# A Perceiver layer on one core: the first loads in halves, the second key block in a score bank, the next chunk's context in the ordinary buffer, sums of weights ahead of the queries

## The edit

Wk and the first context are loaded in halves, in turn, and each half has a semaphore of its own; ScalarE and VectorE split the first half of the context right behind the first part of Wk. The second key block is written to half of the score bank `sc0`, and runs ahead of the first value block; within the first block four matmuls of zeros stand between its halves. The second chunk's context goes into the ordinary buffer `raw`, as soon as the first context is split (`x0_ready` at 4), and the wait of the sigmoids on `x_ready`, needed for the old place, is gone. On VectorE all sums of Wv, and two of the rests, stand ahead of the rest of the queries, and the rest of key block 2 stands ahead of the last two rests and of the first combinations.

```diff
@@ -148,7 +148,7 @@
             return ap.rearrange("p a b -> p (a b)").rearrange("p (k n) -> p k n", k=KE)
 
         wk_raw, wv_raw = as_rows(probs[:, 0, 0:2, :]), as_rows(probs[:, 0, 2:4, :])
-        wq_raw = raw1 = as_rows(probs[:, 1, 2:4, :])
+        wq_raw = as_rows(probs[:, 1, 2:4, :])
         x_sb = probs[:, 1, 0, :].rearrange("p (a n) -> p a n", a=LT)
         xn = probs[:, 1, 1, :].rearrange("p (a n) -> p a n", a=LT)
         spare = kst_f32[:, 1, :, :, :, :].rearrange("p i j r n -> p (i j r n)")
@@ -166,12 +166,13 @@
         vp = stack.enter_context(nc.psum_tensor("vp", [P, E], F32))
         acc = stack.enter_context(nc.psum_tensor("acc", [P, G, L], F32))
         k2, v2 = (p[:].rearrange("p (r n) -> p r n", r=2) for p in (kp, vp))
+        k0 = (k2, sc[0][:, 0:CH].rearrange("p (r n) -> p r n", r=2), k2, k2)
 
         x_loaded, wq_loaded, wo_loaded = sem("x_loaded"), sem("wq_loaded"), sem("wox_loaded")
-        wk_loaded, wv_loaded, ctx_loaded = sem("wk_loaded"), sem("wv_loaded"), sem("ctx_loaded")
+        wv_loaded, ctx_loaded = sem("wv_loaded"), sem("ctx_loaded")
+        wk_loaded, ctx0_loaded = [sem(f"wk_loaded{i}") for i in range(2)], [sem(f"ctx0_loaded{i}") for i in range(2)]
         ident_zero, const_ready, chain = sem("ident_zero"), sem("const_ready"), sem("dve_chain")
         var_ready, sd_ready, xn_ready = sem("var_ready"), sem("sd_ready"), sem("xn_ready")
-        ctx1_loaded = sem("ctx1_loaded")
         xnT_made, xnT_ready, q_made = sem("xnT_made"), sem("xnT_ready"), sem("q_made")
         one_ready, zeros_ready = sem("one_ready"), sem("zeros_ready")
         xn1_ready, xn1T_made, xn1T_ready = sem("xn1_ready"), sem("xn1T_made"), sem("xn1T_ready")
@@ -255,8 +256,10 @@
 
         @block.sync
         def _(sp):
-            sp.dma_start(wk_raw, wkT).then_inc(wk_loaded, 16)
-            sp.dma_start(raw[:], ctxT[0]).then_inc(ctx_loaded, 16)
+            for half in range(2):
+                at = slice(2 * half, 2 * half + 2)
+                sp.dma_start(wk_raw[:, at, :], wkT[:, at, :]).then_inc(wk_loaded[half], 16)
+                sp.dma_start(raw[:, at, :], ctxT[0][:, at, :]).then_inc(ctx0_loaded[half], 16)
             sp.dma_start(wv_raw, wvT).then_inc(wv_loaded, 16)
             sp.dma_start(x_sb, x_rows).then_inc(x_loaded, 16)
             sp.dma_start(wq_raw, wqT).then_inc(wq_loaded, 16)
@@ -294,8 +297,8 @@
 
             stack_rows(0, 0)
             stack_rows(0, 1)
-            sp.wait_ge(q_made, 1)
-            sp.dma_start(raw1, ctxT[1]).then_inc(ctx1_loaded, 16)
+            sp.wait_ge(x0_ready, 4)
+            sp.dma_start(raw[:], ctxT[1]).then_inc(ctx_loaded, 16)
             stack_queries()
             sp.wait_ge(wk_ready, 8)
             for q in range(2, 4):
@@ -352,8 +355,6 @@
                     act.wait_ge(probs_used, c * TC + (t - 1))
                 elif t == 0:
                     act.wait_ge(wv_ready if g >= 2 else wk_ready, 8)
-                elif g >= 2:
-                    act.wait_ge(x_ready, 7)
                 nc.scalar.activation(probs[:, t % 2, g, :], sc[g % 2][:], ACT.Sigmoid).then_inc(probs_ready, 1)
 
             def k_part(m):
@@ -375,8 +376,9 @@
                 nc.scalar.activation(v_at(par, 0), v2, ACT.Copy).then_inc(v11_saved, 1)
 
             def wk_round(n):
-                act.wait_ge(wk_loaded, 16)
-                if n > 4:
+                if n <= 4:
+                    act.wait_ge(wk_loaded[FIRST_W[n - 1][1]], 16)
+                else:
                     act.wait_ge(wk_summed, n - 4)
                 source, to = w_part(wk_raw, wk, 0, wk_sum, n)
                 nc.scalar.activation(to[:, :, 0, :], source, ACT.Copy).then_inc(wk_hi, 1)
@@ -389,7 +391,7 @@
                 nc.scalar.activation(to[:, :, 0, :], source, ACT.Copy).then_inc(wv_hi, 1)
 
             def x0_round(n):
-                act.wait_ge(ctx_loaded, 16)
+                act.wait_ge(ctx0_loaded[X0[n - 1][0]], 16)
                 source, to = x0_part(n)
                 nc.scalar.activation(to[:, :, 0, :], source, ACT.Copy).then_inc(x0_hi, 1)
 
@@ -397,38 +399,38 @@
                 act.wait_ge(k0_made, q + 1)
                 if q >= 2:
                     act.wait_ge(hi_moved[q - 2], MOVED)
-                nc.scalar.activation(kr_hi[:, q % 2, :, :], k2, ACT.Copy).then_inc(k_hi if q else k11_hi, 1)
+                nc.scalar.activation(kr_hi[:, q % 2, :, :], k0[q], ACT.Copy).then_inc(k_hi if q else k11_hi, 1)
 
             def v0_part(q):
                 act.wait_ge(v0_made, q + 1)
                 nc.scalar.activation(v_at(0, q), v2, ACT.Copy).then_inc(v0_saved, 1)
 
             wk_round(1)
+            x0_round(1)
             wk_round(2)
-            x0_round(1)
-            x0_round(2)
             wk_round(3)
             wk_round(4)
+            x0_round(2)
             wv_round(1)
             wv_round(2)
             wv_round(3)
             k0_part(0)
             wv_round(4)
             roots(nc, act, mv, var_ready, sd_ready, 0)
-            v0_part(0)
             x0_round(3)
             x0_round(4)
             k0_part(1)
+            v0_part(0)
             for a in range(LT):
                 queries_from(a)
             table(nc, keep, ACT.Sigmoid)
             v0_part(1)
             for n in range(5, 9):
                 wk_round(n)
+            for n in range(5, 9):
+                wv_round(n)
             act.wait_ge(q_made, 1)
             nc.scalar.activation(qr_hi, sc[0][:], ACT.Copy, scale=SCALE).then_inc(q_hi, 1)
-            for n in range(5, 9):
-                wv_round(n)
             for q in range(2, 4):
                 k0_part(q)
                 v0_part(q)
@@ -466,7 +468,7 @@
             own = Chain(dve, chain)
             norm = Layernorm(nc, dve, x_sb, xn, stats, mv, own, var_ready, sd_ready, 0, xn_ready)
 
-            def x_sums(n, i, raw=raw):
+            def x_sums(n, i):
                 b11, b12, b21, b22 = (quarter(raw, j, k) for k in range(2) for j in range(2))
                 if i == 3:
                     nc.vector.tensor_tensor(b11, b12, b11, ALU.subtract).then_inc(x_step, 1)
@@ -480,25 +482,23 @@
                     nc.vector.tensor_tensor(tmp[:], b21, tmp[:], ALU.subtract).then_inc(x_step, 1)
                     dve.wait_ge(x_step, n * 4 + 4)
 
-            def x_rest(n, i, raw=raw):
+            def x_rest(n, i):
                 dve.wait_ge(x_hi, n * 7 + i)
                 nc.vector.tensor_tensor(xc[:, i - 1, :, 1, :], x_source(raw, i), f32(xc[:, i - 1, :, 0, :]),
                                         ALU.subtract).then_inc(x_ready, 1)
 
-            def x_combo(m, i, raw=raw):
-                if i == 1 and raw is raw1:
-                    dve.wait_ge(ctx1_loaded, 16)
-                elif i == 1:
+            def x_combo(m, i, first=False):
+                if i == 1:
                     dve.wait_ge(ctx_loaded, m * 16)
-                x_sums(m - 1, i, raw)
-                if raw is not raw1:
+                x_sums(m - 1, i)
+                if not first:
                     dve.wait_ge(v_made, (m - 2) * 7 + i)
                 elif i <= 2:
                     dve.wait_ge(v0_made, 2)
                 elif i >= 6:
                     dve.wait_ge(v0_made, 4)
                 nc.vector.tensor_copy(xc[:, i - 1, :, 0, :], x_source(raw, i)).then_inc(x_hi, 1)
-                x_rest(m - 1, i, raw)
+                x_rest(m - 1, i)
 
             def wk_rest(n):
                 dve.wait_ge(wk_hi, n)
@@ -534,7 +534,7 @@
                     dve.wait_ge(k11_hi, 1)
                 if q >= 2:
                     dve.wait_ge(lo_moved[q - 2], MOVED)
-                nc.vector.tensor_tensor(kr_lo[:, q % 2, :, :], k2, f32(kr_hi[:, q % 2, :, :]),
+                nc.vector.tensor_tensor(kr_lo[:, q % 2, :, :], k0[q], f32(kr_hi[:, q % 2, :, :]),
                                         ALU.subtract).then_inc(k_lo if q else k11_lo, 1)
 
             def k_first_rest(m, first=False):
@@ -577,11 +577,11 @@
                 nc.vector.tensor_tensor(bits[:], bits[:], piece[:, t % 2, :], ALU.bitwise_or).then_inc(piece_used, 1)
 
             wk_rest(1)
+            x0_rest(1)
             wk_rest(2)
-            x0_rest(1)
-            x0_rest(2)
             wk_rest(3)
             wk_rest(4)
+            x0_rest(2)
             wv_rest(1)
             wv_rest(2)
             dve.wait_ge(x_loaded, 16)
@@ -599,28 +599,28 @@
                 w_sum(wk_raw, wk_sum, n, wk_summed)
             for n in range(5, 9):
                 wk_rest(n)
-            w_sum(wv_raw, wv_sum, 1, wv_summed)
+            for n in range(1, 5):
+                w_sum(wv_raw, wv_sum, n, wv_summed)
+            wv_rest(5)
+            wv_rest(6)
             dve.wait_ge(q_hi, 1)
             nc.vector.scalar_tensor_tensor(out=qr_lo, in0=sc[0][:], scalar=SCALE, in1=f32(qr_hi),
                                            op0=ALU.mult, op1=ALU.subtract).then_inc(q_lo, 1)
-            for n in range(2, 5):
```

(28 more changed lines are left out.)

## What the kernel has to compute

```python
def _L0_xattn_ref(query, key, value, Wq, Wk, Wv, Wo):
    q = (query @ Wq.T).reshape(B, L, H, D) * scale
    k = (key @ Wk.T).reshape(B, -1, H, D)
    v = (value @ Wv.T).reshape(B, -1, H, D)
    scores = jax.nn.sigmoid(jnp.einsum('blhd,bshd->bhls', q, k))
    o = jnp.einsum('bhls,bshd->blhd', scores, v).reshape(B, L, E)
    return o @ Wo.T

x = x + _L0_xattn_ref(_layernorm(x), ctx_1024, ctx_1024, Wq, Wk, Wv, Wo)
x = x + _L0_attn_ref(_layernorm(x), ...)
x = x + _L0_ffn_ref(_layernorm(x), ...)
```

## The kernel as it stood

| what | value |
|---|---|
| median of 3 runs | 1941.37 us (1937.66 to 1943.26) |
| the profiled execution | 1944.18 us, span 1942.5 us |
| mean granted clock of TensorE | 0.997 |
| PE busy | 1924.0 us (99%) |
| DVE busy | 1213.4 us (62%) |
| ACT busy | 1006.1 us (52%) |
| PE busy in the first 9.77 us | 5.83 us |
| PE busy from 30.30 to 40.00 us | 6.01 us |

### One profiled run, no edit

How to read it: one execution, slowest core, us unless ns; L and a number is a source line. 1 busy time by engine, 2 the same in 40 slices (tenths; PEclk the granted TensorE clock), 3 DMA queues, 4 the chain that set the end, 5 groups by cost and what they waited for, 6 DMA issues and landing times. The chain is left out here.

```text
span 1942.5 us, 50730 instructions
## 1 busy us (share of the span) xinstructions
PE 1924.0 (99%) x19364; PEld 1719.3 (89%) x19365; DVE 1213.4 (62%) x2113; ACT 1006.1 (52%) x1132; POOL 4.3 (0%) x16
## 2 busy tenths in 40 slices
PE   8999999999999999999999999999999999999999
PEld 7988889998888988889998888988889998857998
DVE  6576676766667676676766667676676766436222
ACT  4545455554544545455554544545455554544764
POOL 0000000000000000000000000000000000000000
PEclk8999999999999999999999999999999999999999
DMA  6656566565665656566565665655566564454774
GB/s 201 158 145 147 157 153 167 140 156 152 149 159 149 166 142 147 157 152 167 140 156 152 146 162 148 166 142 147 157 153 167 140 157 111 102 213 159 279 281 159
DMA packets 127963, 310.92 MB, mean 160 GB/s; under 512 B 33808, under 2 KB 33808, under 8 KB 108944
## 3 DMA queue, kind: packets, MB, share of 16 engines
q1 hardware_dynamic: 95808, 214.88, 43.7%
q10 hardware_dynamic: 32112, 95.43, 15.9%
HBM read 153.95 MB, written 0.52 MB: 80 GB/s over the span
## 5 line engine op out<-in xcount | busy, mean ns | idle before, releaser
L357 ACT ACTIVATE probs<-sc 128x1024 f32<-128x1024 f32 x784 | 761.4, 1024 | 734.6 <-PE sc L735 727.9
L720 PE MATMUL vp<-more_weights,x_combos 128*128 128x256 f32 x4032 | 517.2, 277 | 0.0
L699 PE MATMUL kp<-x_combos,weights_r 128*128 128x256 f32 x4032 | 517.1, 277 | 0.0
L720 PEld LDWEIGHTS vp<-more_weights,x_combos 128*128 128x128 f32 x4032 | 487.1, 188 | 0.0
L699 PEld LDWEIGHTS kp<-x_combos,weights_r 128*128 128x128 f32 x4032 | 486.8, 188 | 0.0
L735 PE MATMUL sc<-rows_r,k_stack_r 96*128 96x256 f32 x3136 | 440.4, 283 | 0.8 <-ACT probs L357 0.8
L735 PEld LDWEIGHTS sc<-rows_r,k_stack_r 96*128 96x128 f32 x3136 | 393.2, 188 | 43.5 <-issue 40.7
L752 PE MATMUL acc<-probs,v 128*32 128x256 f32 x6272 | 359.9, 381 | 0.0
L550 DVE TENSOR_TENSOR parts<-parts,kp 128x512 f32<-128x512 f32 x240 | 164.7, 686 | 278.4 <-PE kp L699 278.3
L752 PEld LDWEIGHTS acc<-probs,v 128*32 128x32 f32 x6272 | 193.2, 110 | 130.7 <-ACT probs L357 0.4
L485 DVE TENSOR_TENSOR x_combos<-ctx_raw,x_combos 128x512 fp32r<-128x512 f32 x235 | 162.6, 692 | 8.0
(11 more groups left out here) (157 smaller groups left out, 871.1 us busy)
## 6 DMA issues: line engine op xcount, KB each, us to landing
k_stack_r<-k_rows_hi SPq DMA_DIRECT2D x784, 64.0 KB, 2.4
k_stack_r<-k_rows_lo SPq DMA_DIRECT2D x784, 64.0 KB, 2.0
k_stack_r<-k_stack_r SPq DMA_DIRECT2D x196, 256.0 KB, 3.0
ctx_raw<-ctxT_dram ACTq DMA_DIRECT2D x47, 1024.0 KB, 5.8
weights<-w_all_dram ACTq DMA_DIRECT2D x176, 256.0 KB, 5.3
w_raw<-w_all_dram SPq DMA_DIRECT2D x44, 1024.0 KB, 4.8
weights<-wqk_dram SPq DMA_DIRECT2D x2, 1024.0 KB, 10.4
probs<-wkT_dram SPq DMA_DIRECT2D x1, 1024.0 KB, 4.9
```

Source lines behind the costliest of these rows:

```text
L357: nc.scalar.activation(probs[:, t % 2, g, :], sc[g % 2][:], ACT.Sigmoid).then_inc(probs_ready, 1)
L699: last = nc.tensor.matmul(k2[:, r, :], wk[i - 1][:, k, a, r * P:(r + 1) * P], xc[:, i - 1, k, b, :], start=i in FRESH and n == 0, stop=n = ...
L720: last = nc.tensor.matmul(v2[:, r, :], xc[:, i - 1, k, b, r * P:(r + 1) * P], wv_c[i - 1][:, k, a, :], start=i in FRESH and n == 0, stop=n ...
```

## Measured

Run time stayed within half a per cent, down by 0.19%.

The changed kernel takes 1937.87 us (median of 20 runs, 1932.1 to 1939.17), the kernel before in the same comparison 1942.16 us (median of 20, 1935.22 to 1945.52). The ratio is 0.9981, with a 95% interval of 0.9974 to 0.9989: faster by 0.19%, less than the 0.3% on which the prediction put half of its chances, and inside its range of 1931.8 to 1939.2 us. The profiled execution took 1939.17 us with a span of 1937.5 us (before: 1942.5 us).

What follows compares the result with a forecast made beforehand. The prediction took TensorE to bound the kernel past the prologue. It summed 2.3 us (start) + 5.9 us (hole and clock) - 1.5 us (new waits) = 6.7 us, for 1935.2 us, with a range of 1931.8 to 1939.2 us.

Steps and rivals of the forecast that it cites:

- the 0.3%: Whole kernel: faster by over 0.3% (below 1935.5 us) at chance 0.5, within 0.3% at 0.46, slower at 0.04.
- The hole ahead of key block 3 and its clock: Before key block 3: 3.8 us of idle and 2.1 us of slow matmuls go, 5.9 us in all.
- The start: First key block: earlier first matmul and quicker rate, less a new wait between its halves, gain about 2.3 us net.
- 2.7 us sooner: Kernel start: the first real matmul comes at 7.1 us, 2.7 us sooner.
- 1.6 us of new wait: First block: its second half waits about 1.6 us for operands, of which zeros fill 1 us.
- 1.4 us from the quicker rate: First block: running at the quicker rate gives 1.4 us back.
- each half to come 1.3 us earlier than the whole: Loads of Wk and the first context: a half should come 1.3 us earlier.
- New small waits: At the transposes and the second value block, with operands from VectorE no sooner: 1 to 2 us lost, 1.5 in the sum.
- Nothing behind the first scores takes it back: After the first scores, at 48.07 us before: the time by which they start earlier is kept to the end.
- the forecast's way to a slower time: Loop: loads, scores and sigmoids start in another phase, losing 0.25 us in each of 49 chunks, giving 1947 us; held unlikely.

## Review

### Why the prediction was right on the main hole and too high on the gain

The main cause: VectorE makes the rest of key block 2 at 33.5 us and not at 39.3 us, so TensorE no longer stands idle for 3.76 us ahead of key block 3 (the last of the four), and does not run that block at half clock. Without this order, and with all the rest of the change, the kernel took 1.0004 (0.9993 to 1.0014) of the time before, and the idle 3.76 us were back; with the whole change it took 0.9981 (0.9974 to 0.9989). The lists of VectorE and ScalarE were put back together, so which of the moved items counts most is not shown.

Point by point, by the start of groups of matmuls on TensorE, in one execution of each kernel:

- **The hole ahead of key block 3 and its clock, forecast at 3.8 us of idle time and 2.1 us of slow matmuls, 5.9 us: right.** From the queries' first matmul to the block it was 40.07 - 23.60 = 16.47 us before and is 35.53 - 22.98 = 12.55 us now, 3.92 us less. From the block to the first scores it was 8.00 us and is 7.00 us, of which 1.18 us are a new wait: 2.18 us less but for that. With 13 matmuls of zeros in the hole of the kernel before, and VectorE as late as ever, the second part alone came: 5.76 us and not 8.00, at a granted clock of 1.00 (2.4 GHz), where before it was 0.51 (1.2 GHz) over the block. In the Trainium skill, the page "TensorE: Matmul & The Clock Gate" tells in its section "HAM oscillation — how this bites in real kernels" of a kernel whose waits between groups of matmuls sent the engine back to the low clock, so that each next group started at it; these traces agree, with 5.34 us for 24 matmuls behind the idle 3.76 us and 3.10 us where zeros filled most of it.
- **The start, forecast at 2.3 us net: this step failed; it gave 0.62 us at the queries.** (The forecast's own terms, 2.7 us sooner, 1.6 us of new wait and 1.4 us from the quicker rate, make 2.5 us.) It put the first real matmul at 7.1 us, and it came at 8.15. Its operands were ready at 7.38 us (6.69 + 0.69), but the zeros that run first held TensorE until 8.15 us. (In two other executions of this start it came at 7.51 us, and the second half of the block still at 11.75 and 11.82 us.) It also took each half to come 1.3 us earlier than the whole. The first half of Wk was used 0.97 us earlier and that of the context 2.34 us earlier, but the second half of Wk only at 8.66 us, 2.9 us later than the whole Wk before, and the second half of the context landed near 10.0 us, where the whole one was used at 8.36. So the second half of the block starts at 11.97 us, 2.2 us behind the first, after 1.04 us of zeros and 1.17 us of idle time, where 1.6 us were forecast. The sum: 1.62 us sooner, 2.2 us between the halves, 1.1 us back because the 24 real matmuls take 1.77 + 1.65 us and not 4.52; that is 0.5 us of the 0.62.

  Even these 0.62 us are within what executions differ by: the start of the kernel before, unchanged, reached the queries at 23.60, 23.39 and 22.12 us in three executions, the last of them with its first block at full clock (3.09 us), the changed start at 22.74 to 23.12 us in four.

  With Wk and the context loaded whole again, and all else of the change kept, the second half of the block started at 12.16 us and the first scores at 42.56 us, against 42.53: the halves give nothing here. There the context was ready at 8.25 us and its second half waited on ScalarE's list until 10.35 us, so whole loads with another order of splits may be better than both; that was not tried.
- **New small waits, forecast at 1 to 2 us: the size was right by luck, the place was not.** The forecast looked for them at the transposes and the second value block; neither has one. TensorE waits for 1.18 us ahead of the first scores, until the stacked queries have landed. The last of their DMAs, 512 KB, was issued at 37.49 us and takes 4.8 us. With the copy made by small DMAs straight from the rows the wait was 0.49 us; with the second context's load at its old time, in front of these moves, it was 1.96 us. The earlier load was not in the forecast's sum, and it gives about 0.8 us, by one execution.
- **Nothing behind the first scores takes it back: right but for 0.5 us.** The first scores lead by 5.54 us, the second by 5.36 us, the MLP by 5.11 us, the end by 5.0 us. A loss of 0.25 us in each of 49 chunks, the forecast's way to a slower time, is not there.
- **From 5 us to 4 us.** The medians are 4.29 us apart, and the ratio's interval is 2.1 to 5.0 us of 1942. The profiled execution of before lay 2.0 us above its median, that of after 1.3 us above its own. Part of the spread of before was seen: its first block took 4.52 us in one execution, 4.24 us in the kernel with only the new order and 3.09 us in the one with zeros in the hole, though none of the three kernels differs there. What share of the missing 0.7 us this is, is not settled.

So 6.7 us were forecast and 5.5 us came at the first scores: 5.9 against 6.1 for the hole and its clock, 2.3 against 0.6 for the start, 1.5 against 1.2 for the waits. Of the 2.4 us by which the medians' 4.29 us fall short of 6.7, the start's 1.7 us, less 0.5 us by which the other two terms were too cautious, are 1.2 us; 0.5 us went between the first scores and the end, and 0.7 us lie between the two profiled executions and the medians. The time of 1937.87 us was in the forecast's range (1931.8 to 1939.2 us), 2.7 us above its 1935.2 us, and on the less favoured side of its 0.3%.

The parts do not add up by themselves, either. The order alone, in the kernel before, led by only 2.36 us at the second scores and measured 0.9991 (0.9982 to 0.9999), for the wait on the queries was then 2.24 us and the clock fell behind it. All the rest alone led by 1.51 us. Together they lead by 5.36 us and not 3.87. The early load of the second context accounts for about 0.8 us of the difference; it shortens the wait, and behind the shorter wait the clock stayed up.

### What to carry to other kernels

Price an idle stretch of TensorE with the slow matmuls behind it, and ask at once what the next late thing is when it closes: here the stacked queries landed near 43.3 us before (issued at 38.49, 4.8 us on their way), well ahead of the scores at 48.07, and TensorE waited 1.18 us for them once the hole was closed, and 2.24 us where only the order was changed. An operand that arrives in halves helps only if the second half is there when the first is used up; look at when the *last* part is used, not the first. Where an engine works off a list in order, the first thing to try is to move the one item that another engine waits for: the new order of two lists carries this change, though alone it kept only 0.9991 (0.9982 to 0.9999) of the time before, and the early load keeps the way free for the moves behind it.

### What the runs showed of the hardware

- The halves of 512 KB came at a lower rate than whole loads of 1024 KB. From 3 to 9 us the queue moved 423 GB/s with whole loads and 319 GB/s with halves, and Wv was first used at 12.49 us and not at 10.88. These are the DMA views of the kernel before and of the changed kernel, from 3 to 9 us:

```profile
DMA packets 342, 2.54 MB, mean 423 GB/s; under 512 B 32, under 2 KB 32, under 8 KB 32
```

```profile
DMA packets 508, 1.91 MB, mean 319 GB/s; under 512 B 57, under 2 KB 57, under 8 KB 492
```

  With whole loads put back in the changed kernel it was 423 GB/s again; over all executions it was 423 to 427 GB/s with whole loads and 319 to 343 GB/s with halves. In the Trainium skill, the page "DMA: Bandwidth & Descriptors" gives in its section "Bandwidth" the rule to batch DMAs to 1 MiB or more for at least 75% of the peak, measured there with DMAs issued from GpSimd. In this case, where SyncE issues them, the loads of 1 MiB are the quicker ones too. Which property of the halves costs the rate (packets of half the size, or the turn between two sources) was not tried.
- The clock after a short pause is not the same in each case. Behind idle times of 1.18, 1.96 and, at the start with whole loads put back, 2.02 us it stayed at 1.00. Behind 2.24 us it fell (0.56 over the 2.34 us from 45.00 us on), and behind 3.76 us it fell both times (0.51 and 0.61 over the block, which took 5.34 and 4.59 us). The first block shows that executions differ: it took 4.52, 4.24 and 3.09 us where the code at the start is the same, behind idle times of 2.52, 2.26 and 1.50 us, as the zeros ahead of it ended at different times. In the Trainium skill, the page "TensorE: Matmul & The Clock Gate" says in its Part 1 that the number of slow matmuls at a kernel's start varies from run to run; the 14 first matmuls of zeros took 4.53, 4.60 and 5.32 us in these three executions, which agrees.
